# The prologue of a fused AdaLN-conditioned mixing and routed LoRA kernel: W's first blocks loaded and transposed earlier, small loads on other queues, the exponential table loaded later

## The chip, the cores and the metric

The kernel runs on one NeuronCore of one Trainium2 chip. The metric is the device time of one launch in microseconds (us), lower is better. The engines are named PE (TensorE, matmuls and transposes; PEld is its weight load), ACT (ScalarE), DVE (VectorE), POOL (GpSimd) and SP (SyncE, which here only issues DMAs). PEq, ACTq and SPq are the sequencers of these engines, which also issue DMAs.

## The reference, cut to what matters

```python
h = gelu(cond @ W0 + b0)                    # (128,128)
h = gelu(h @ W1 + b1)
att = softmax(h @ W2 + b2)                  # (128,8)
agg_w = einsum('bk,koi->boi', att, weight)  # a 32x32 mixing matrix per batch row
agg_b = att @ bias_k
y = einsum('boi,bih->boh', agg_w, x) + agg_b[:, :, None]      # x: (128,32,512)

result = y @ W_base.T + b_base              # W_base: (512,512)
ax = y @ A_w.T                              # A_w: (16,512)
probs = softmax(y @ router_w.T)             # router_w: (8,512)
mixed = einsum('bsr,erq,bse->bsq', ax, cores, probs)
out = x + result + 2 * mixed @ B_w.T
```

## The kernel before, in words

Everything is in float32, and the large products are made from two parts of each operand, a high part (rounded to the matmul's type) and a low part (the rest): high by high, high by low, low by high. In the code a trailing `_h` and `_l` are these parts. ACT makes most high parts (`high_x`, `high_w`, `high_u`), DVE and POOL the low ones (`low_x`, `low_w`, `low_u`).

The batch is cut into 32 tiles of 128 rows (4 batch rows times 32 channels). For each tile t, `product(t, h)` computes x W^T in two column halves of 280 and 256 columns: half 0 carries 256 columns of W and the 24 columns of A_w and the router, stored in `ar_sb` and transposed as `arT`. The result u is mixed by a block matrix made from the condition (`mix_first`, `mix_second`, with `A_h` and `A_l` from POOL and ACT), then the small columns go through the softmax and the experts (`z_transposes`, `core_pair`), and `tail` adds bias and low rank part.

Each engine executes its own list in the order in which it is written by hand; semaphores tie the lists together. The change touches the prologue, which runs once:

- SP issues the loads: cond, W0, W1, `ar_sb` (two loads), W's blocks 0 and 1 (`load_wb`, 256 KB each), x tiles 0 and 1, W's blocks 2 and 3, then sixteen loads of `x_re`. ACT issues b0, b1, W2, b2. POOL issues the mixing weights (`kwn`), `kbrep` and `bb_row`.
- PE transposes the condition, multiplies by W0 (`h1_ps`), waits for ACT's Gelu (`h1_ok`), multiplies by W1 (`h2_ps`). Between these it runs transposes of the identity that nothing reads (`keep_busy`, counts in `WARM`). Then come the transposes of W's blocks (`transposes_w`), of A_w and the router (L619), of x (`transposes_x`), the logits by W2 with b2 and the column sums (L629 to L631), the mixing weights (L636), and tile 0's first half product.
- ACT loads the Gelu table, computes `h1T` and `h2T`, loads the exponential's table by a dummy `exp_one`, copies arT, W's block 1 and x tile 0 as high parts, and computes `cexp`, the exponentials of the condition's softmax. W's block 0 gets its high part on DVE.
- DVE makes low parts, the negated maximum `cnmax`, `kwrep` (the mixing weights, replicated), the masked attention `att_t`, from which PE makes `attcol` and POOL the mixing matrices. Every later low part of the prologue is queued behind these on DVE.
- The half product (0,1) of the second column half waits for `wT_l_ok` to count four blocks: `low_w(3)` on DVE.

Of the kernel before, what the change touches and what calls it, by code (L numbers as in the profile page):

```python
# [8 lines left out]
ACT = mybir.ActivationFunctionType  # L9
AX_X = mybir.AxisListType.X  # L10

P = 128

WARM = {"first": 2, "start": 4, "condT": 3, "h1": 4, "h2": 1}


def adaln_ffn(nc, x, cond, W0, b0, W1, b1, W2, b2, weight, bias_k, W_base, b_base, A_w, B_w,
# [41 lines left out]
    with ExitStack() as ctx:  # L59
# [6 lines left out]
        def sem(name):  # L66
            return ctx.enter_context(nc.semaphore(name))
# [94 lines left out]
        kwrep_ps = banks[:, R1, 0:KO]  # L162
# [38 lines left out]
        def u_ps_of(t, h):  # L201
            return banks[:, u_bank(t, h), 0:COLS[h]]
# [11 lines left out]
        one_set, ones_set, zeros_set, w0_h_ok = sem("one_set"), sem("ones_set"), sem("zeros_set"), sem("w0_h_ok")  # L214
# [49 lines left out]
        def _(sp):  # L264
# [71 lines left out]
        def _(pool):  # L336
# [58 lines left out]
            pool.dma_start(kwn[:], weight.rearrange("(c k) o i one -> (k o) c (i one)", c=KCH)).then_inc(ld_kw, 16)  # L395
            pool.dma_start(kbrep[:], bias_k.unsqueeze(0).to_broadcast([SPT, KC, CH])).then_inc(ld_kb, 16)
# [83 lines left out]
        def _(pe):  # L480
            def product(t, h, c0=0, c1=DC):


                if c0 > 0:
                    pass
                elif t == 0:
                    pe.wait_ge(wT_l_ok, DC // 2 * (h + 1))
                    if h == 0:
                        pe.wait_ge(arT_l_ok, 1)
                elif t == 2:  # L490
                    pe.wait_ge(u_l_ok, u_no(0, h))
                elif t >= LATE:
                    if h == 0:
                        pe.wait_ge(u_l_ok, u_no(LATE - 1, t - LATE))
                    elif t == LATE:
                        pe.wait_ge(u_l_ok, u_no(LAST, 0))
                    else:
                        pe.wait_ge(final_half_ok, half_no(27, 1))
                elif t > 2:
                    pe.wait_ge(u_l_ok, u_no(t - 1, h))  # L500
                if c0 == 0 and h == 0 and t > 0:
                    wait_low_x(pe, t)
                for c in range(c0, c1):
                    if t == 0 and h == 0:
                        pe.wait_ge(xT_ld_ok, c // (DC // 2) + 1)
# [105 lines left out]
            keep_busy(WARM["h1"])  # L611
            pe.wait_ge(ld_w1, 16)
            pe.wait_ge(h1_ok, 1)
            pe.matmul(pz[:, 0:P], W1_sb[:], h1T[:], start=True, stop=True).then_inc(h2_ps, 1)
            keep_busy(WARM["h2"])
            transposes_w(0)
# [5 lines left out]
            transposes_w(1)  # L622
            transposes_x(0)
# [9 lines left out]
            pe.wait_ge(kw4_ok, 1)  # L633
            pe.wait_ge(arT_l_ok, 1)
            for c in range(KCH):
                last = pe.transpose(kwrep_ps[:, c * P:(c + 1) * P], kw4[:, c].rearrange("p s i -> p (s i)"), ident[:])  # L636
            last.then_inc(kwrep_ps_ok, 1)
# [4 lines left out]
            pe.wait_ge(kwrep_ok, 1)  # L642
# [4 lines left out]
            product(1, 0)  # L647
# [68 lines left out]
        def _(act):  # L716
# [69 lines left out]
            act.activation(h1T[:], pz[:, P:2 * P], ACT.Gelu, bias=b0_col[:, 0:1]).then_inc(h1_ok, 1)  # L786
            act.wait_ge(ld_b1, 16)
            act.wait_ge(h2_ps, 1)
            act.activation(h2T[:], pz[:, 0:P], ACT.Gelu, bias=b1_col[:, 0:1]).then_inc(h2_ok, 1)
            act.activation(exp_one[:], one[:], ACT.Exp)  # L790
# [3 lines left out]
            high_w(1)  # L794
            high_x(0)
# [75 lines left out]
        def _(dve):  # L871
# [76 lines left out]
            def low_w(c):  # L948
                if c == 0:
                    dve.wait_ge(w0_h_ok, 1)  # L950
                else:
                    dve.wait_ge(wT_h_ok, c)
# [23 lines left out]
            dve.wait_ge(wT_ps, 1)  # L976
            dve.tensor_copy(WT_h[:, :, 0, 0:P], w_banks[0].rearrange("p (k o) -> p k o", k=DC)).then_inc(w0_h_ok, 1)
            low_w(0)
            dve.wait_ge(arT_h_ok, 1)
# [6 lines left out]
            dve.wait_ge(kwrep_ps_ok, 1)  # L986
            dve.tensor_copy(kwrep[:].rearrange("p k o -> p (k o)"), kwrep_ps).then_inc(kwrep_ok, 1)
# [109 lines left out]
```

## Time and profile before

| | |
|---|---|
| median of 3 runs | 153.89 us (153.65 to 157.21) |
| the profiled execution's own time | 153.74 us |
| its span, first to last instruction | 151.9 us |
| PE busy | 147.5 us, 97% of the span |
| DVE busy | 132.2 us, 87% |
| POOL, ACT busy | 118.5 us, 77.8 us |
| tile 0's first half product in the chain | starts at 10.17 us |
| half product (0,1) in the chain | starts at 14.87 us |

The profiled execution's time is 1.84 us more than its span, and it lies 0.15 us under the median. Busy time of PE counts overlapping instructions once; where its matmuls stand back to back, one is 270 to 290 ns long in its row but the next begins some 120 to 130 ns after it.

### The profile page before, as it was taken

What the parts mean: (1) busy time and instruction counts of PE and PEld (TensorE: products, weight loads), DVE (VectorE), ACT (ScalarE), POOL (GpSimd) and SP (SyncE); (2) the same over time, 40 slices, a digit from 0 to 9 for tenths busy, and PEclk for the clock granted to TensorE, in tenths of its full rate; (3) what the DMA queues carried; (4) which work ended last, traced back from release to release, by engine and by line L of the source; (5) the groups of instructions that cost most, each with busy time, mean ns of one, the idle gap of its engine ahead of it and who ended that gap; (6) DMA issues with size and microseconds to landing.
All of it is one profiled execution on the core that took longest, in us unless ns stands there. A gap on an engine that the chain in (4) does not pass through costs nothing.

```text
span 151.9 us, 3635 instructions
## 1 busy us (share of the span) xinstructions
PE 147.5 (97%) x1161; PEld 144.9 (95%) x1161; DVE 132.2 (87%) x274; ACT 77.8 (51%) x237; POOL 118.5 (78%) x164
## 2 busy tenths in 40 slices
PE   7999999999999999999999999999999999999992
PEld 6899999899999999999999999999999999999981
DVE  4389979999999997999999999999999999877872
ACT  2567677554546272644446462726444464624441
POOL 7864787989898989898787879797887878796030
PEclk9999999999999999999999999999999999999999
DMA  3999943189999996858393927666343525030306
GB/s 73 272 280 185 192 77 141 52 262 199 240 268 235 304 236 222 214 172 243 108 274 110 254 91 227 192 203 217 138 138 107 173 73 188 19 139 4 138 30 246
DMA packets 27552, 26.34 MB, mean 173 GB/s; under 512 B 2756, under 2 KB 18884, under 8 KB 27534
## 3 DMA queue, kind: packets, MB, share of 16 engines
q1 hardware_dynamic: 26764, 25.87, 63.1%
q8 instruction: 9, 0.15, 0.5%
q0 software_dynamic: 192, 0.11, 0.4%
q10 hardware_dynamic: 578, 0.14, 0.4%
q14 instruction: 9, 0.07, 0.2%
HBM read 17.67 MB, written 8.39 MB: 171 GB/s over the span
## 4 chain that ended last, share of the span: by engine, by line
PE 92%; DVE 4%; issue 1%; ACT 1%; DVEq 0%; ACTq 0%
PE banks L507 59%; PE banks L518 15%; PE banks L575 5%; PE pz L556 2%; PE banks L584 2%; PE pz L564 2%; DVE z L917 2%; PE banks L589 1%; PE pz L565 1%; PE banks L602 1%; DVE u_l L873 1%; PE banks L596 1%; PE banks L549 1%; DVE tail_w L1029 0%; PE pz L610 0%
## 5 line engine op out<-in xcount | busy, mean ns | idle before, releaser
L507 PE MATMUL banks<-WT_h,xT_h 128*128 128x280 f32 (+1 forms) x256 | 75.1, 293 | 0.2 <-DVE u_l L873 0.2
L507 PE MATMUL banks<-WT_l,xT_h 128*128 128x280 f32 (+1 forms) x256 | 73.2, 286 | 0.0
L507 PE MATMUL banks<-WT_h,xT_l 128*128 128x280 f32 (+1 forms) x256 | 73.1, 286 | 0.0
L730 ACT ACTIVATE u_h<-banks 128x280 fp32r<-128x280 f32 (+1 forms) x64 | 25.2, 393 | 47.0 <-PE banks L507 46.7
L507 PEld LDWEIGHTS banks<-WT_h,xT_h 128*128 128x128 f32 x256 | 48.1, 188 | 0.5 <-DVE u_l L873 0.3
L507 PEld LDWEIGHTS banks<-WT_l,xT_h 128*128 128x128 f32 x256 | 48.2, 188 | 0.0
L507 PEld LDWEIGHTS banks<-WT_h,xT_l 128*128 128x128 f32 x256 | 48.1, 188 | 0.0
L339 POOL TENSOR_TENSOR xT_l<-xT,xT_h 128x512 fp32r<-128x512 f32 x29 | 37.7, 1299 | 2.6 <-ACT xT_h L724 0.4
L882 DVE STREAM_TRANSPOSE xT<-x_re 128x512 f32<-128x512 f32 x30 | 33.2, 1106 | 0.3 <-issue 0.3
L873 DVE TENSOR_TENSOR u_l<-banks,u_h 128x280 fp32r<-128x280 f32 (+1 forms) x64 | 27.5, 430 | 5.8 <-ACT u_h L730 5.2
L917 DVE SCALAR_TENSOR_TENSOR z<-small,rinv,eprob 128x128 f32<-128x128 f32 x32 | 25.1, 824 | 1.6
L345 POOL TENSOR_TENSOR term<-kwrep,attcol 128x512 f32<-128x512 f32 x16 | 16.8, 1051 | 4.0 <-ACT attcol L803 2.8
L724 ACT ACTIVATE xT_h<-xT 128x512 fp32r<-128x512 f32 x30 | 18.7, 625 | 1.6 <-DVE xT L882 1.6
L379 POOL TENSOR_TENSOR A_l<-ablk,A_h 128x256 fp32r<-128x256 f32 x16 | 11.9, 745 | 9.4 <-ACT A_h L735 9.0
L518 PE MATMUL banks<-u_h,A_h 128*128 128x280 f32 (+1 forms) x64 | 18.4, 288 | 0.0
L518 PE MATMUL banks<-u_h,A_l 128*128 128x280 f32 (+1 forms) x64 | 18.3, 286 | 0.0
L518 PE MATMUL banks<-u_l,A_h 128*128 128x280 f32 (+1 forms) x64 | 18.2, 285 | 0.0
L935 DVE TENSOR_TENSOR out_sb<-banks,x_sb 128x512 f32<-128x512 f32 x26 | 17.6, 677 | 0.0
L741 ACT ACTIVATE eprob<-small,nmax 128x8 f32<-128x8 f32 x32 | 9.4, 295 | 9.5 <-DVE nmax L909 9.5
L575 PE MATMUL banks<-tail_w,tail_s 128*128 128x256 f32 x64 | 13.1, 286 | 0.0
L349 POOL TENSOR_TENSOR term<-term 128x256 f32<-128x256 f32 x16 | 11.8, 739 | 1.3
L518 PEld LDWEIGHTS banks<-u_h,A_h 128*128 128x128 f32 x64 | 12.1, 189 | 0.0
(131 smaller groups left out, 204.5 us busy)
## 6 DMA issues: line engine op xcount, KB each, us to landing
x_sb<-in_x_dram SPq DMA_DIRECT2D x32, 256.0 KB, 3.5
out_dram<-out_sb SPq DMA_DIRECT2D x31, 256.0 KB, 2.3
x_re<-in_x_dram SPq DMA_DIRECT2D x60, 128.0 KB, 5.2
Wb_sb<-in_L_ffn_W_base_dram SPq DMA_DIRECT2D x4, 256.0 KB, 4.1
W_sb<-in_L_cond_W_dram SPq DMA_DIRECT2D x2, 64.0 KB, 2.5
out_dram<-out_sb ACTq DMA_DIRECT2D x1, 128.0 KB, 1.9
out_dram<-out_sb SPq DMA_DIRECT2D x1, 128.0 KB, 2.0
cond_sb<-in_cond_dram SPq DMA_DIRECT2D x1, 64.0 KB, 2.2
```

The source lines that it names most:

```text
L339: pool.tensor_tensor(xT_l[:, t % TBUFS], xT[:, t % 2], xT_h[:, t % TBUFS].bitcast(F32), ALU.subtract).then_inc(xT_lp_ok, 1)
L345: pool.tensor_tensor(term[:], kwrep[:].unsqueeze(1).to_broadcast([P, 2, KC, CH]), attcol[:, 2 * p:2 * p + 2, :].unsqueeze(3).to_broadcast( ...
L379: pool.tensor_tensor(A_l[:, p % ABUFS].rearrange("p n t -> p (n t)"), ablk[:].rearrange("p n s o -> p (n s o)"), A_h[:, p % ABUFS].rearran ...
L507: last = pe.matmul(u_ps_of(t, h), a[:, t % TBUFS, c, :], w[:, c, h, 0:COLS[h]], start=(c == 0 and n == 0), stop=(c == DC - 1 and n == 2))
L518: last = pe.matmul(banks[:, bank, 0:COLS[h]], left[:, a, n, :], right[:, t % UBUFS, h, 0:COLS[h]], start=(m == 0), stop=(m == 2))
L575: last = pe.matmul(banks[:, bank, 0:OH], tail_s[:, t // 2 % 2, t % 2, :], tail_w[:, h * OH:(h + 1) * OH], start=False, stop=True, skip_gro ...
L724: act.activation(xT_h[:, t % TBUFS], xT_ps_of(t) if t < EARLY else xT[:, t % 2], ACT.Copy).then_inc(xT_h_ok, 1)
L730: act.activation(u_h[:, t % UBUFS, h, 0:COLS[h]], u_ps_of(t, h), ACT.Copy).then_inc(u_h_ok, 1)
L873: return dve.tensor_tensor(out_, whole, high.bitcast(F32), ALU.subtract)
L882: dve.transpose(xT[:, t % 2].rearrange("p c (s i) -> p c s i", s=SPT), x_re[:, slot:slot + SPT].rearrange("p s (d c) -> p c s d", c=DC)).t ...
L917: dve.scalar_tensor_tensor(out=z[:, n], in0=small[:, n, 0:R].unsqueeze(1).to_broadcast([P, E, R]), scalar=rinv[:, n:n + 1], in1=eprob[:, n ...
L935: dve.tensor_tensor(out_sb[:, t % OBUFS, :].rearrange("p (h o) -> p h o", h=2), banks[:, t % 4:r1_bank(t) + 1:r1_bank(t) - t % 4, 0:OH], x ...
```

## The change

- W1, A_w and the router are loaded by ACT's queue instead of SP's, so W's block 0 is the third load of SP instead of the sixth. W2 and b2 are loaded by POOL's queue, behind `kwn`, instead of ACT's.
- PE transposes W's block 0 between the two products of the condition's layers, and block 1 right after the second, then the mixing weights, x tile 0, A_w with the router, and the logits. `WARM` loses three of the four identity transposes after the first layer and the one after the second.
- The mixing weights' transposes go to bank 2 instead of the bank of arT, and DVE copies them earlier.
- The high part of W's block 0 moves from DVE to ACT, between the two Gelus.
- ACT loads the exponential's table behind block 1, x tile 0 and arT.
- The half products (0,0) and (1,0) run in another order of their 12 matmuls: four high by high, four high by low, four low by high (`high_first`), with a wait ahead of each group, and the other products are left as they were.

Cut to its core:

```diff
-WARM = {"first": 2, "start": 4, "condT": 3, "h1": 4, "h2": 1}
+WARM = {"first": 2, "start": 4, "condT": 3, "h1": 1}
...
-        kwrep_ps = banks[:, R1, 0:KO]
+        kwrep_ps = banks[:, 2, 0:KO]
...
@@ SP
             sp.dma_start(cond_sb[:], cond).then_inc(ld_cond, 16)
             sp.dma_start(W0_sb[:], W0).then_inc(ld_w0, 16)
-            sp.dma_start(W1_sb[:], W1).then_inc(ld_w1, 16)
-            sp.dma_start(ar_sb[0:R, :], A_w).then_inc(ld_ar, 16)
-            sp.dma_start(ar_sb[R:SM, :], router_w).then_inc(ld_ar, 16)
             load_wb(0)
...
@@ POOL, behind kwn
+            pool.dma_start(W2_sb[:], W2).then_inc(ld_w2, 16)
+            pool.dma_start(b2_row[:], b2.unsqueeze(0)).then_inc(ld_b2, 16)
...
@@ PE
+            def high_first(t):
+                pe.wait_ge(xT_h_ok, t + 1)
+                if t == 0:
+                    pe.wait_ge(wT_h_ok, OB // 2)
+                    pe.wait_ge(arT_h_ok, 1)
+                for c in range(DC):
+                    pe.matmul(u_ps_of(t, 0), xT_h[:, t, c, :], WT_h[:, c, 0, 0:COLS[0]], start=(c == 0), stop=False)
+                if t == 0:
+                    pe.wait_ge(wT_l_ok, OB // 2)
+                    pe.wait_ge(arT_l_ok, 1)
+                for c in range(DC):
+                    pe.matmul(u_ps_of(t, 0), xT_h[:, t, c, :], WT_l[:, c, 0, 0:COLS[0]], start=False, stop=False)
+                for c in range(DC):
+                    pe.wait_ge(xT_ld_ok, c // (DC // 2) + 1 if t == 0 else t + 2)
+                    last = pe.matmul(u_ps_of(t, 0), xT_l[:, t, c, :], WT_h[:, c, 0, 0:COLS[0]],
+                                     start=False, stop=(c == DC - 1))
+                last.then_inc(u_ps, 1)
...
-            transposes_x(1)
-            product(0, 0)
+            transposes_x(1)
+            high_first(0)
+            pe.wait_ge(kwrep_ok, 1)
             transposes_w(2)
...
-            product(1, 0)
+            high_first(1)
...
@@ ACT
             act.dma_start(b0_col[:], b0.unsqueeze(1)).then_inc(ld_b0, 16)
+            act.dma_start(W1_sb[:], W1).then_inc(ld_w1, 16)
             act.dma_start(b1_col[:], b1.unsqueeze(1)).then_inc(ld_b1, 16)
-            act.dma_start(W2_sb[:], W2).then_inc(ld_w2, 16)
-            act.dma_start(b2_row[:], b2.unsqueeze(0)).then_inc(ld_b2, 16)
+            act.dma_start(ar_sb[0:R, :], A_w).then_inc(ld_ar, 16)
+            act.dma_start(ar_sb[R:SM, :], router_w).then_inc(ld_ar, 16)
...
@@ DVE
             dve.tensor_reduce(wsum_a[:], ar_sb[:], AX_X, ALU.add).then_inc(wsum_a_ok, 1)
-            dve.wait_ge(wT_ps, 1)
-            dve.tensor_copy(WT_h[:, :, 0, 0:P], w_banks[0]...).then_inc(w0_h_ok, 1)
             low_w(0)
+            dve.wait_ge(kwrep_ps_ok, 1)
+            dve.tensor_copy(kwrep[:]..., kwrep_ps).then_inc(kwrep_ok, 1)
+            low_w(1)
             dve.wait_ge(arT_h_ok, 1)
             low(WT_l[:, :, 0, OH:OH + SM], arT...).then_inc(arT_l_ok, 1)
-            low_w(1)
             low_x(0)
```

On PE, from the identity transposes behind the condition's first product to the last step ahead of tile 0's first half product, the list before reads (pz holds the condition's products, banks the other results):

```order
L584 MATMUL banks<-ident 128x128 x4
L614 MATMUL pz<-h1T,W_sb 128x128
L584 MATMUL banks<-ident 128x128
L589 MATMUL banks<-ident,Wb_sb 128x128 x4
L619 MATMUL banks<-ident,ar_sb 128x24 x4
L589 MATMUL banks<-ident,Wb_sb 128x128 x4
L596 MATMUL banks<-ident,x_sb 128x128 x4
L629 MATMUL pz<-W_sb,h2T 128x8
L630 MATMUL pz<-b_row,ones_row 128x8
L631 MATMUL pz<-ident,wsum_a 128x24
L636 MATMUL banks<-ident,kw 128x128 x2
L596 MATMUL banks<-ident,x_sb 128x128 x4
```

The same stretch of the changed kernel, with the first group of the product behind it:

```order
L597 MATMUL banks<-ident 128x128
L602 MATMUL banks<-ident,Wb_sb 128x128 x4
L628 MATMUL pz<-h1T,W_sb 128x128
L602 MATMUL banks<-ident,Wb_sb 128x128 x4
L632 MATMUL banks<-ident,kw 128x128 x2
L609 MATMUL banks<-ident,x_sb 128x128 x4
L637 MATMUL banks<-ident,ar_sb 128x24 x4
L645 MATMUL pz<-W_sb,h2T 128x8
L646 MATMUL pz<-b_row,ones_row 128x8
L647 MATMUL pz<-ident,wsum_a 128x24
L609 MATMUL banks<-ident,x_sb 128x128 x4
L513 MATMUL banks<-WT_h,xT_h 128x280 x4
```

Four identity transposes are gone, a block of W stands ahead of the second layer's product, and the mixing weights stand ahead of x and arT.

On ACT, from the Gelu's table to the exponentials of the condition, before:

```order
L783 ACT_TABLE_LOAD
L783 ACTIVATE gelu_one<-one 128x1
L786 ACTIVATE h1T<-pz,b_col 128x128
L789 ACTIVATE h2T<-pz,b_col 128x128
L790 ACT_TABLE_LOAD
L790 ACTIVATE exp_one<-one 128x1
L792 ACTIVATE WT_h<-banks 128x4x24
L757 ACTIVATE WT_h<-banks 128x4x128
L724 ACTIVATE xT_h<-banks 128x512
L797 ACTIVATE cexp,csum<-pz,cnmax 128x8
```

and in the changed kernel:

```order
L795 ACT_TABLE_LOAD
L795 ACTIVATE gelu_one<-one 128x1
L798 ACTIVATE h1T<-pz,b_col 128x128
L768 ACTIVATE WT_h<-banks 128x4x128
L802 ACTIVATE h2T<-pz,b_col 128x128
L768 ACTIVATE WT_h<-banks 128x4x128
L735 ACTIVATE xT_h<-banks 128x512
L806 ACTIVATE WT_h<-banks 128x4x24
L808 ACT_TABLE_LOAD
L808 ACTIVATE exp_one<-one 128x1
L810 ACTIVATE cexp,csum<-pz,cnmax 128x8
```

The second table load now stands directly ahead of the condition's exponentials, with one more block copy (128x4x128) ahead of it.

On POOL, from the first load to the copy of the mixing weights that PE transposes, before:

```order
L395 DMA kwn<-in_L_cond_weight_dram 128x2x32
L396 DMA kbrep<-in_L_cond_bias_k_dram 32x1x32
L397 DMA bb_row<-in_L_ffn_b_base_dram 1x16x32
L398 MEMSET core_h 128x96
L399 MEMSET core_hl 128x96
L400 MEMSET tail_w 128x512
L402 MEMSET tail_s 32x512
L405 COPY kw<-kwn 128x256
```

and in the changed kernel:

```order
L392 DMA kwn<-in_L_cond_weight_dram 128x2x32
L393 DMA W_sb<-in_L_cond_W_dram 128x8
L394 DMA b_row<-in_L_cond_b_dram 1x8x1
L395 DMA kbrep<-in_L_cond_bias_k_dram 32x1x32
L396 DMA bb_row<-in_L_ffn_b_base_dram 1x16x32
L397 MEMSET core_h 128x96
L398 MEMSET core_hl 128x96
L399 MEMSET tail_w 128x512
L401 MEMSET tail_s 32x512
L404 COPY kw<-kwn 128x256
```

Two more DMAs stand ahead of the copy.

## Rows read from the trace of the kernel before

**Rows 1.** The page: PE's busy time and share, and the granted clock in 40 slices.

```profile
PE 147.5 (97%) x1161; PEld 144.9 (95%) x1161; DVE 132.2 (87%) x274; ACT 77.8 (51%) x237; POOL 118.5 (78%) x164
...
PEclk9999999999999999999999999999999999999999
```

**Rows 2.** The chain that ended last, 0 to 20 us: start, length, what.

```profile
4.75 0.85 PE banks L584 x4
5.60 0.53 PE pz L614 x2
...
6.34 0.55 PE banks L589 x4
6.89 0.59 PE banks L619 x4
7.48 0.68 PE banks L589 x4
8.16 0.48 PE banks L596 x4
8.64 0.12 PE pz L629 x2
...
9.31 0.37 PE banks L636 x2
...
10.17 1.61 PE banks L507 x12
...
14.87 1.62 PE banks L507 x12
```

**Rows 3.** SP's queue, 0 to 26 us: start, length, issue.

```profile
1.66 0.43 SPq L280 DMA_DIRECT2D W_sb<-in_L_cond_W_dram  x1
...
3.01 0.83 SPq L266 DMA_DIRECT2D Wb_sb<-in_L_ffn_W_base_dram  x2
```

**Rows 4.** DMAs of 3.0 to 3.3 us: the last number is us from issue to landing.

```profile
Wb_sb<-in_L_ffn_W_base_dram SPq DMA_DIRECT2D x1, 256.0 KB, 2.8
```

**Rows 5.** ACT's instructions, 0 to 24 us, with idle time ahead and its releaser.

```profile
2.16 0.54 ACTq L781 DMA_DIRECT2D b_row<-in_L_cond_b_dram  x1
2.73 1.28 ACT L783 ACT_TABLE_LOAD   x1 [2.73 <-issue]
...
4.85 0.37 ACT L786 ACTIVATE h1T<-pz,b_col 128x128 f32<-128x128 f32 x1 [0.62 <-PE pz L610]
...
6.61 1.28 ACT L790 ACT_TABLE_LOAD   x1
7.91 0.20 ACT L790 ACTIVATE exp_one<-one 128x1 f32<-128x1 f32 x1
8.02 0.23 ACT L792 ACTIVATE WT_h<-banks 128x96 fp32r<-128x96 f32 x1
8.19 0.60 ACT L757 ACTIVATE WT_h<-banks 128x512 fp32r<-128x512 f32 x1
8.69 0.59 ACT L724 ACTIVATE xT_h<-banks 128x512 fp32r<-128x512 f32 x1
10.28 0.27 ACT L797 ACTIVATE cexp<-pz,cnmax 128x8 f32<-128x8 f32 x1 [1.00 <-DVE cnmax L985]
```

**Rows 6.** POOL's instructions, 0 to 26 us.

```profile
3.20 0.53 POOL L397 DMA_DIRECT2D bb_row<-in_L_ffn_b_base_dram  x1
...
5.14 0.40 POOL L405 COPY kw<-kwn 128x256 f32<-128x256 f32 x1
...
8.41 0.60 POOL L418 DMA_DIRECT2D cores_sb<-in_L_ffn_cores_dram  x1 [0.29 <-POOL bb_hl L415]
```

**Rows 7.** DVE's instructions, 0 to 26 us.

```profile
10.87 0.48 DVE L992 SCALAR_TENSOR_TENSOR att_t<-cexp,crinv,tmask 128x256 f32<-128x256 f32 x1
...
13.21 1.30 DVE L873 TENSOR_TENSOR WT_l<-banks,WT_h 128x512 fp32r<-128x512 f32 x2
...
22.76 0.42 DVE L873 TENSOR_TENSOR u_l<-banks,u_h 128x256 fp32r<-128x256 f32 x1 [0.30 <-ACT u_h L730]
```

More of the change, by code:

```diff
@@ L212, in adaln_ffn @@
         rows_back, tail_rows = sem("rows_back"), sem("tail_rows")
-        one_set, ones_set, zeros_set, w0_h_ok = sem("one_set"), sem("ones_set"), sem("zeros_set"), sem("w0_h_ok")
+        one_set, ones_set, zeros_set = sem("one_set"), sem("ones_set"), sem("zeros_set")
         warm_set = sem("warm_set")
@@ L486, in product @@
                 elif t == 0:
-                    pe.wait_ge(wT_l_ok, DC // 2 * (h + 1))
-                    if h == 0:
-                        pe.wait_ge(arT_l_ok, 1)
+                    pe.wait_ge(wT_l_ok, OB)
                 elif t == 2:
@@ L503, in product @@
                 for c in range(c0, c1):
-                    if t == 0 and h == 0:
-                        pe.wait_ge(xT_ld_ok, c // (DC // 2) + 1)
                     for n, (a, w) in enumerate(((xT_h, WT_h), (xT_h, WT_l), (xT_l, WT_h))):
@@ L611, in _ @@
             keep_busy(WARM["h1"])
+            transposes_w(0)
             pe.wait_ge(ld_w1, 16)
@@ L614, in _ @@
             pe.matmul(pz[:, 0:P], W1_sb[:], h1T[:], start=True, stop=True).then_inc(h2_ps, 1)
-            keep_busy(WARM["h2"])
-            transposes_w(0)
+            transposes_w(1)
+            pe.wait_ge(kw4_ok, 1)
+            for c in range(KCH):
+                last = pe.transpose(kwrep_ps[:, c * P:(c + 1) * P], kw4[:, c].rearrange("p s i -> p (s i)"), ident[:])
+            last.then_inc(kwrep_ps_ok, 1)
+            transposes_x(0)
             pe.wait_ge(ld_ar, 32)
@@ L621, in _ @@
             last.then_inc(arT_ps, 1)
-            transposes_w(1)
-            transposes_x(0)
             pe.wait_ge(ld_w2, 16)
@@ L632, in _ @@
                       start=True, stop=True).then_inc(clog_ps, 1)
[L633 to L637, printed above, removed]
             transposes_x(1)
-            product(0, 0)
+            high_first(0)
+            pe.wait_ge(kwrep_ok, 1)
             transposes_w(2)
             pe.wait_ge(sel_ok, 1)
-            pe.wait_ge(kwrep_ok, 1)
             pe.wait_ge(att_t_ok, 1)
@@ L786, in _ @@
             act.activation(h1T[:], pz[:, P:2 * P], ACT.Gelu, bias=b0_col[:, 0:1]).then_inc(h1_ok, 1)
+            high_w(0)
             act.wait_ge(ld_b1, 16)
@@ L789, in _ @@
             act.activation(h2T[:], pz[:, 0:P], ACT.Gelu, bias=b1_col[:, 0:1]).then_inc(h2_ok, 1)
-            act.activation(exp_one[:], one[:], ACT.Exp)
+            high_w(1)
+            high_x(0)
             act.wait_ge(arT_ps, 1)
@@ L793, in _ @@
                            ACT.Copy).then_inc(arT_h_ok, 1)
-            high_w(1)
-            high_x(0)
+            act.activation(exp_one[:], one[:], ACT.Exp)
             act.wait_ge(cnmax_ok, 1)
@@ L948, in low_w @@
             def low_w(c):
[L949 to L952, printed above, removed]
+                dve.wait_ge(wT_h_ok, c + 1)
                 cols = slice(c % 2 * P, (c % 2 + 1) * P)
@@ L975, in _ @@
             dve.tensor_reduce(wsum_a[:], ar_sb[:], AX_X, ALU.add).then_inc(wsum_a_ok, 1)
-            dve.wait_ge(wT_ps, 1)
-            dve.tensor_copy(WT_h[:, :, 0, 0:P], w_banks[0].rearrange("p (k o) -> p k o", k=DC)).then_inc(w0_h_ok, 1)
             low_w(0)
+            dve.wait_ge(kwrep_ps_ok, 1)
+            dve.tensor_copy(kwrep[:].rearrange("p k o -> p (k o)"), kwrep_ps).then_inc(kwrep_ok, 1)
+            low_w(1)
             dve.wait_ge(arT_h_ok, 1)
@@ L985, in _ @@
             dve.tensor_reduce(cnmax[:], pz[:, P:P + KC], AX_X, ALU.max, negate=True).then_inc(cnmax_ok, 1)
-            dve.wait_ge(kwrep_ps_ok, 1)
-            dve.tensor_copy(kwrep[:].rearrange("p k o -> p (k o)"), kwrep_ps).then_inc(kwrep_ok, 1)
             dve.wait_ge(cexp_ok, 1)
```

## The prediction

> **What bounds the kernel now.** I read the page first. PE is busy for 97% of the span and its granted clock shows no dip in any of the 40 slices [rows 1], so whatever the change gives must shorten PE's list or close a gap in it. From tile 2 on nothing is edited. The question is therefore how much earlier PE reaches the point where the steady loop starts, and whether the rest of the prologue follows it.
>
> Second I read the chain of waits over the first 20 us [rows 2]. It stays on PE almost without a break: from 4.75 us, where the identity transposes behind the condition's first layer start, to 10.17 us, where tile 0's first half product starts, twelve groups follow each other and no other engine stands between. That stretch is 5.42 us long, and the change rewrites it. The reader should also look at the speed of one and the same operation. Four identity transposes take 0.85 us there, 0.21 us each, and four transposes of x a few microseconds later take 0.48 us, 0.12 us each. The row of the granted clock reads the same for both, so I take the speed from the durations alone: somewhere around 6.5 us PE becomes nearly twice as fast. A step moved ahead of this point costs the slow price.
>
> Third I read the other engines' lists in the same stretch. ACT computes the condition's exponentials `cexp` at 10.28 us after a wait of 1.00 us for the maximum [rows 5]. DVE makes `att_t` at 10.87 us and the low parts of W's blocks 2 and 3 from 13.21 to 14.51 us [rows 7], and half product (0,1), which needs them, starts at 14.87 us [rows 2]. So DVE is only 0.36 us ahead of PE there. That is the second limit: PE can't run away from DVE by more than this unless DVE too gets earlier.
>
> **The change part by part.**
>
> *Fillers and order on PE.* Four identity transposes go, 0.85 for four [rows 2]: minus 0.85. W's block 0 moves ahead of the second layer's product, into the slow stretch. At the slow price its four transposes cost 0.85 us instead of the 0.55 us that they took: plus 0.30. The other groups (second layer 0.53, block 1 0.68, mixing weights 0.37, x 0.48, arT 0.59, the logits' three steps from 8.64 to 9.31, the second x like the first, 0.48) keep their lengths. New length 5.42 - 0.85 + 0.30 = 4.87 us, so the product would start at 4.75 + 4.87 = 9.62 us, 0.55 us earlier. The 0.68 of block 1 and the 0.37 of the mixing weights may hold some 0.1 us of handover each, compared with 0.12 a transpose; without it the gain is 0.75. I take 0.55, the sum of the rows as they stand.
>
> *Block 0's load.* SP has it third, at 1.66 us, where W1's load stood, instead of at 3.01 us [rows 3]. It landed 2.8 us after its issue [rows 4]. The same distance gives 4.46 us. PE wants it at 4.75 + 0.21 = 4.96 us. It is covered by 0.5 us. The other bound is that it lands where it landed before, 3.01 + 2.8 = 5.81 us: then PE waits 0.85 us. I take 0 because the issue is what moved, and keep 0.85 for the range. All later loads of SP move up with it by 1.35 us, and none of them was waited for in the rows of the chain.
>
> *ACT's queue.* It issues five loads instead of four. At the dearest price there, 0.54 [rows 5], the Gelu table load starts at about 3.27 instead of 2.73 us and ends at 4.55, and the dummy Gelu at 4.75; `h1T` started at 4.85 us, after 0.62 us of waiting for PE [rows 5]. Cost zero, covered by that wait with 0.1 us left. Behind `h1T` stands a new wait, for block 0's transposes. Queued behind it on ACT is `h2T`, for which the whole condition waits. Block 0 is transposed by 5.81, its copy takes 0.5 us to the next start (8.19 to 8.69 [rows 5]), so ACT is free at about 6.4; the second layer's product ends at 4.75 + 0.21 + 0.85 + 0.53 = 6.34. Cost 0 to 0.1 us, and none of it reaches PE, which has block 1, the mixing weights, x and arT to transpose before it wants `h2T`.
>
> *POOL's queue.* Two more DMAs stand ahead of the copy `kw`. The nearest rows are 0.60 for 128 short rows and 0.53 for one row [rows 6], so the copy moves from 5.14 to 6.27 us and ends at 6.67. PE now wants it at 6.34 + 0.68 = 7.02 us, where before it came at 9.31. Covered by 0.35 us; at twice the price of the two DMAs PE would wait 0.8 us, and less than zero is not possible, since nothing goes from POOL's list. I take 0: both prices are rows of the same queue.
>
> *DVE.* The copy of block 0's high part goes to ACT, and `kwrep` moves forward. Both lie ahead of `cnmax`, in a stretch where DVE waits; no gain of their own.
>
> *The exponential's table.* Before, it was loaded right behind `h2T` at 6.61 us, and `cexp` waited for another engine anyway. Now it stands between arT's copy and `cexp`. PE finishes x tile 0 at 7.02 + 0.37 + 0.48 = 7.87 and arT at 8.46 us. ACT: copy of x until 8.45, arT's copy to about 8.65 (0.17 from start to start), table 1.30, dummy 0.11 [rows 5]: `cexp` at about 10.1 instead of 10.28 us. If block 1 and the mixing weights shed their 0.2, it is 9.9. The maximum is ready before: the logits end at 8.46 + 0.67 = 9.13, and DVE needs one low part of x behind arT. So the table load takes the place of the wait for the maximum, and the DVE list behind `cexp` moves up by 0.2 to 0.4 us, I take 0.3, which is less than PE's 0.55.
>
> The sets of tables have a page in the Trainium skill ("ScalarE: Activation LUTs", section "What ACT_TABLE_LOAD costs"): a switch costs a load of about 1.28 us and a drain of about 1.38 us more. The trace has 1.28 for the load and the next instruction 1.30 us after its start, with `h2T` ended right ahead of it at 6.60; no such drain is to be seen [rows 5]. By the row `cexp` comes at 10.1, by the page at 11.4.
>
> *The order high first.* The twelve matmuls are the same ones. It helps only where a low part is late: with arT copied at 8.65, its low part, then x's two halves at 0.3 to 0.4 us each are done at about 9.6 us, when PE starts. Zero.
>
> *What is late next.* PE alone would start (0,1) at 14.87 - 0.55 = 14.32. DVE ends the low part of block 3 at 14.51 - 0.3 = 14.2 [rows 7], and a handover of about 0.1 brings PE to 14.3. The two limits meet. Further on, the low part of u at 22.76 us waited 0.30 us for ACT and PE [rows 7], and this leads into the chain of z and the first expert product; it moves with PE. From there everything moves by the same amount. POOL was idle ahead of its first mixing product, waiting for the attention's column from ACT, and its two extra DMAs go into that idle time.
>
> The sum: 153.74 (the profiled execution, span 151.9 with 1.84 around it) - 0.55 = **153.2 us**. Against the median, 0.15 us higher, the same sum gives 153.3; I keep 153.2.
>
> **The rivals.**
>
> *A new wait eats the gain.* The copy of the mixing weights or block 0 comes later than PE wants it, or the exponentials don't get earlier. For it: three handovers now have covers of only 0.1 to 0.5 us where they had none to keep. The bound of block 0 is 0.85 us, of the mixing weights 0.8. With half of one the time is 153.2 + 0.4 = 153.6, with the whole 154.05. Against it: each cover is positive by the rows.
>
> *PE stays slow for longer; this one is slower than before.* The place is the stretch from 6.34 us to the first product. Before, PE worked without a break from 1.1 us until it sped up. Now there is less work in the list, the fillers that bridged the Gelu are gone, and any wait for block 0 stands just ahead of the point of change. If PE does the 24 instructions from block 1 to the second x (4 + 2 + 4 + 4 + 6 + 4, each product of the condition counted as two passes) at 0.21 instead of 0.12 us, that is 24 x 0.09 = 2.2 us, and DVE, behind it, can't make it up. Time 153.2 + 2.2 = 155.4. It decides from about a quarter of that, where the gain is gone. Against it: the list has no hole by my sum, so PE is as continuously busy as before. The Trainium skill's page "TensorE: Matmul & The Clock Gate", section "What's actually happening", says that the engine starts throttled and that sustained activity releases it; by that rule the removed fillers are no loss as long as real work stands in their place, and a hole is.
>
> *The table switch costs what the page says.* Were `cexp` late by a drain of the size of the load, 1.3 us (a row's length), DVE's list would be 1.0 us late instead of 0.3 early, and (0,1) would start at 14.51 + 1.0 + 0.1 = 15.6 instead of 14.87: time 153.74 + 0.75 = 154.5. The load before shows none of it.
>
> *More comes out.* The handovers of 0.2 us vanish and DVE follows, since `cexp` also gets earlier: gain 0.75 to 1.0, time 152.7 to 153.0.
>
> **How the numbers follow.** The forecast, 153.2 within 0.25, has 0.56. A new wait (153.4 to 154.1) has 0.22, PE slow for longer 0.07, the table 0.03, more gain 0.12. The range reaches from 152.6, below the larger gain, to 154.4, which holds the new waits whole and the beginnings of the two slow cases. About 2% (3.1 us) is what a measurement of this kernel can tell from no change. No case but an extreme of the slow PE reaches it, and one of the three runs shown was 157.21, so I leave 0.03 for slower, 0.02 for faster, 0.95 within.
>
> **What would show it.** In the profile after, tile 0's first half product should start at about 9.6 us, block 0's transposes at 5.0 with no wait for its load, four of them lasting 0.85 us; the mixing weights' transposes without a wait; `cexp` at 10.1 directly behind the dummy exponential; (0,1) at 14.3; and PE without idle time until the expert product near 27 us. The prediction is wrong if the span moves by more or less than what PE has won at (0,1), if PE waits for block 0 or for the copy of the mixing weights, or if transposes behind 6.5 us still take 0.2 us each.

## The result, and the profile after

The changed kernel takes 154.82 us (median of 7, 154.57 to 158.23), the kernel before 153.89: the ratio is 1.0061, with a 95% interval of 1.0042 to 1.0079. It is slower by 0.9 us, which is clear of the noise but under 1%, where 0.55 to 0.7 us less was forecast. Medians here count every execution, while the ratios leave out those more than 1.5% above the fastest of the same kernel, of which both kernels have some near 157 us. The profiled execution of the changed kernel took 154.61 us, with a span of 152.8 us against 151.9.

PE first. These are the first matmuls of the half products (0,0), (0,1) and (3,0) in the kernel before, in the timeline (start, length; the timeline gives the start of the instruction, the chain of [rows 2] the end of the piece ahead of it, so its 10.17 is 9.99 here):

```profile
9.99 0.37 PE L507 MATMUL banks<-WT_h,xT_h 128*128 128x280 f32 x1
...
14.80 0.40 PE L507 MATMUL banks<-WT_h,xT_h 128*128 128x256 f32 x1
...
22.60 0.38 PE L507 MATMUL banks<-WT_h,xT_h 128*128 128x280 f32 x1
```

And the timeline of the changed kernel from the one filler behind the first layer to the same places, with idle time ahead and what ended it:

```profile
4.48 0.38 PE L597 MATMUL banks<-ident 128*128 128x128 f32 x1
5.56 0.75 PE L602 MATMUL banks<-ident,Wb_sb 128*128 128x128 f32 x4 [0.70 <-DMA Wb_sb<-in_L_ffn_W_base_dram]
6.15 0.39 PE L628 MATMUL pz<-h1T,W_sb 128*128 128x128 f32 x2
6.41 0.75 PE L602 MATMUL banks<-ident,Wb_sb 128*128 128x128 f32 x4
7.42 0.44 PE L632 MATMUL banks<-ident,kw 128*128 128x128 f32 x2 [0.26 <-POOL kw L404]
...
10.24 0.75 PE L513 MATMUL banks<-WT_h,xT_h 128*128 128x280 f32 x4
...
15.07 0.39 PE L502 MATMUL banks<-WT_h,xT_h 128*128 128x256 f32 x1
...
23.48 0.37 PE L502 MATMUL banks<-WT_h,xT_h 128*128 128x280 f32 x1 [0.37 <-POOL xT_l L336]
```

Three waits stand where [rows 2] had none: for block 0 (0.70), for the mixing weights (0.26), and for POOL's low part of x tile 3 (0.37). Start against start, PE is 0.25 us late at (0,0), 0.27 at (0,1) and 0.88 at (3,0); the span is 0.9 us longer. So a quarter of the loss lies on PE's own stretch and two thirds (0.61) arise between (0,1) and (3,0), where nothing of PE's list was edited. All of the 0.61 stands at the last of the three waits: the matmul ahead of it starts 0.03 us before (3,0) in the kernel before and 0.64 us before it in the changed one.

POOL, whose rows answer to [rows 6]:

```profile
6.97 0.40 POOL L404 COPY kw<-kwn 128x256 f32<-128x256 f32 x1 [0.79 <-DMA kwn<-in_L_cond_weight_dram]
9.07 0.39 POOL L408 TENSOR_TENSOR kbblk<-kbrep,skmask 32x128 f32<-32x128 f32 x1 [1.70 <-DMA kbrep<-in_L_cond_bias_k_dram]
...
12.44 1.52 POOL L419 DMA_DIRECT2D Bw_sb<-in_L_ffn_B_w_dram  x2
13.97 1.06 POOL L342 TENSOR_TENSOR term<-kwrep,attcol 128x512 f32<-128x512 f32 x1
...
22.06 1.28 POOL L336 TENSOR_TENSOR xT_l<-xT,xT_h 128x512 fp32r<-128x512 f32 x1
```

The same two steps in the kernel before:

```profile
13.31 1.05 POOL L345 TENSOR_TENSOR term<-kwrep,attcol 128x512 f32<-128x512 f32 x1 [2.78 <-ACT attcol L803]
...
21.03 1.29 POOL L339 TENSOR_TENSOR xT_l<-xT,xT_h 128x512 fp32r<-128x512 f32 x1
```

Before, POOL had been idle for 2.78 us when the attention column came. Now it comes to its first mixing product at 13.97 us straight from issuing B_w's DMAs, 0.55 us after the column is there (ACT, next fence, 13.04 + 0.38). Its low part of x tile 3 starts 1.03 us later (0.66 of it is there at the first mixing product, and 0.33 more comes from the step L361 in between, 0.94 us long instead of 0.61), and that used up the 0.28 us between its end (21.03 + 1.29 = 22.32) and PE's start at 22.60.

The chain that ended last says the same. In the kernel before it stays on PE over the 20 us of [rows 2]. In the changed kernel it runs from POOL's load of b_base through POOL's list and reaches PE only at (3,0):

```profile
4.32 5.15 DMA bb_row<-in_L_ffn_b_base_dram
...
13.97 1.07 POOL term L342
...
22.06 1.28 POOL xT_l L336
...
23.48 1.80 PE banks L502 x12
```


ACT, which answers to [rows 5]:

```profile
9.24 1.28 ACT L808 ACT_TABLE_LOAD   x1
10.53 0.20 ACT L808 ACTIVATE exp_one<-one 128x1 f32<-128x1 f32 x1
10.64 0.25 ACT L810 ACTIVATE cexp<-pz,cnmax 128x8 f32<-128x8 f32 x1
...
13.04 0.38 ACT L816 ACTIVATE attcol<-banks 128x256 f32<-128x256 f32 x1
```

`cexp` comes at 10.64 us, directly behind the table load, 0.36 us later than before. Last the loads, where all of this begins. The last number is us from issue to landing, first in the kernel before:

```profile
kwn<-in_L_cond_weight_dram POOLq DMA_DIRECT2D x1, 32.0 KB, 3.0
...
kbrep<-in_L_cond_bias_k_dram POOLq DMA_DIRECT2D x1, 4.0 KB, 2.6
...
bb_row<-in_L_ffn_b_base_dram POOLq DMA_DIRECT2D x1, 2.0 KB, 2.8
```

and in the changed kernel (the whole run's issues, and W's block 0 in the window of its issue, which answers to [rows 4]):

```profile
kwn<-in_L_cond_weight_dram POOLq DMA_DIRECT2D x1, 32.0 KB, 5.1
...
kbrep<-in_L_cond_bias_k_dram POOLq DMA_DIRECT2D x1, 4.0 KB, 5.3
...
bb_row<-in_L_ffn_b_base_dram POOLq DMA_DIRECT2D x1, 2.0 KB, 5.2
...
Wb_sb<-in_L_ffn_W_base_dram SPq DMA_DIRECT2D x1, 256.0 KB, 3.9
```

A load of 4 KB takes twice as long to land as before.

### The profile page after: what moved, and what is told of

Read it like the earlier page. It is cut to its first block, busy times and chain, and to the rows that moved or that the text cites. A ratio compares the mean times of both kernels' runs of the same rounds, so it can differ in the third digit from the quotient of the medians.

```text
span 152.8 us, 3628 instructions
## 1 busy us (share of the span) xinstructions
PE 147.1 (96%) x1157; PEld 143.8 (94%) x1157; DVE 131.9 (86%) x273; ACT 78.4 (51%) x238; POOL 119.8 (78%) x166
## 4 chain that ended last, share of the span: by engine, by line
PE 78%; POOL 10%; DMA 3%; issue 3%; DVE 3%; ACT 1%; POOLq 0%; DVEq 0%; ACTq 0%
PE banks L502 54%; PE banks L531 15%; PE banks L588 5%; DMA bb_row<-in_L_ffn_b_base_dram 3%; PE pz L569 2%; PE pz L577 2%; POOL term L342 1%; PE pz L578 1%; POOL term L346 1%; POOL bb_hl L414 1%; POOL xT_l L336 1%; POOL Bw_sb L419 1%; POOL ablk L361 1%; POOL term L352 1%; POOL kwn L392 1%
## 5 line engine op out<-in xcount | busy, mean ns | idle before, releaser
L502 PE MATMUL banks<-WT_h,xT_h 128*128 128x256 f32 (+1 forms) x248 | 72.6, 293 | 0.5 <-POOL xT_l L336 0.4
L502 PE MATMUL banks<-WT_l,xT_h 128*128 128x256 f32 (+1 forms) x248 | 70.8, 286 | 0.0
L502 PE MATMUL banks<-WT_h,xT_l 128*128 128x256 f32 (+1 forms) x248 | 70.7, 285 | 0.0
L502 PEld LDWEIGHTS banks<-WT_h,xT_h 128*128 128x128 f32 x248 | 46.6, 188 | 1.1 <-issue 0.6
L502 PEld LDWEIGHTS banks<-WT_l,xT_h 128*128 128x128 f32 x248 | 46.7, 188 | 0.0
L502 PEld LDWEIGHTS banks<-WT_h,xT_l 128*128 128x128 f32 x248 | 46.6, 188 | 0.0
```

## The experiments

Twelve runs were made, the last of them the changed kernel again. The letters of the theories are those of the expectations. A: the wide loads, moved up, slow the small ones, and POOL starts late. B: the loss is made ahead of 15 us and POOL only follows. C: the new order with the table load on the path costs the time. D: a hole in PE's work sometimes puts its speed-up off.

**POOL's three late DMAs moved ahead** of the steps that wait for kbrep and b_base:

```diff
             pool.tensor_copy(kw4[:], ...).then_inc(kw4_ok, 1)
+            pool.dma_start(cores_sb[:], ...).then_inc(ld_cores, 16)
+            for n in range(2):
+                pool.dma_start(Bw_sb[:, :, n, :], ...).then_inc(ld_bw, 16)
...
-            pool.dma_start(cores_sb[:], ...)   (and B_w's two, behind bb_l_ok)
```

> The changed kernel with one move on POOL: the three DMAs that it issues for the experts' cores and B_w stand ahead of the steps that wait for kbrep and b_base, not behind them. Theory A (POOL sets the end: its list reaches the first mixing product at 13.97 us, 0.55 us after the attention column is there, and PE then waits 0.37 us for POOL's low part of x tile 3 at 23.48 us): POOL starts mixing at about 13.5 us, half product (3,0) starts at 22.9 to 23.0 instead of 23.48, and the time falls by about 0.5 us, to about 154.3. Theory B (what was lost was lost on PE, ACT and DVE before 15 us, and POOL only follows): mixing may start earlier, the time stays at 154.8.

Measured: 154.99 us, 1.0061 of before (1.0038 to 1.0084). POOL now waited 2.88 us for the attention column, and PE never for POOL, but the column itself came late in the profiled execution (155.11 us). Four transposes of x were still slow there:

```profile
8.33 1.06 PE L609 MATMUL banks<-ident,x_sb 128*128 128x128 f32 x4
```

against 7.70 and 0.65 in the first profile of the changed kernel. POOL was early, as A has it, and the median did not move; the fastest execution fell from 154.57 to 154.10. This is what brought up theory D.

**The old loads, the new order:**

```diff
+            sp.dma_start(W1_sb[:], W1); A_w and router_w behind it   (SP, as before)
-            pool: W2, b2;  act: W1, A_w, router_w                    (back to ACT: W2, b2)
```

> The changed kernel with every load on the queue and in the place of the kernel before; the new order on PE, ACT and DVE stays. Theory A (the loads of SP, moved up by 1.35 us, slow the small loads, which start POOL late): kwn, kbrep and b_base land 2.6 to 3.0 us after issue as before, POOL is ready long before the attention column, PE doesn't wait at (3,0); block 0 lands at 5.8 us, so PE waits 0.9 us for it instead of 0.7, but no longer for the mixing weights: about 154.3 us. Theory C (the new order itself, with the table load on the path, costs the time): 154.8 or more.

Measured: 154.72 us, ratio 1.0047 (1.0022 to 1.0072). The times fall into two groups, six from 153.73 to 154.41 and five from 155.03 to 155.65, and one stands alone at 158.47. The small loads landed as before (kbrep 3.0 us after issue). The profile is of the slower group:

```profile
6.26 1.14 PE L603 MATMUL banks<-ident,Wb_sb 128*128 128x128 f32 x4 [1.32 <-DMA Wb_sb<-in_L_ffn_W_base_dram]
...
8.90 1.06 PE L610 MATMUL banks<-ident,x_sb 128*128 128x128 f32 x4
```

PE stood idle for 1.32 us and did its transposes at the slow speed until about 10 us. C is not supported: with the old loads the new order reaches 153.73.

**The new loads, the old order:**

```diff
-            sp: W1, A_w, router_w;  act: W2, b2
+            act: W1, A_w, router_w; pool: W2, b2                     (kernel before otherwise)
```

> The kernel before with only its loads moved, as the change moves them; PE, ACT and DVE keep the old order and all fillers. Theory A: the small loads land 4 to 5 us after issue, router_w at about 7 us, so DVE starts its low parts 0.7 us late, and POOL reaches the first mixing product at 13.9 us instead of 13.3: slower than before, 154.5 to 154.9 us. Theory C: as fast as the kernel before, 153.9.

Measured: 154.91 us, ratio 1.0073 (1.0051 to 1.0095). The loads alone make the kernel before as slow as the whole change does. In its profile PE waited 1.04 us for router_w at 7.51 us, and the granted clock then fell; the columns are busy times, then the clock, DMA share and GB/s:

```profile
5.00:10.00 5.00, 3.95 (x24) 3.50 (x22) 2.33 (x5) 2.93 (x6) 1.84 (x6) 0.84 1.08 317
10.00:20.00 10.00, 10.00 (x59) 9.60 (x59) 6.99 (x17) 5.15 (x13) 6.81 (x11) 0.74 1.23 193
```

A mean of 0.74 over ten microseconds is a stretch at the lower level, 1.2 GHz, and the rest at 2.4. That execution took 157.41 us, and this is one way to come near 157. No execution near the median of 154.91 was profiled, so how the loads cost 1 us there, by PE's wait for router_w or by POOL, this run leaves open: in its profile POOL was ready 2.44 us before the attention column.

**The exponential's table at its old place:**

```diff
             act.activation(h2T[:], ...).then_inc(h2_ok, 1)
+            act.activation(exp_one[:], one[:], ACT.Exp)
...
-            act.activation(exp_one[:], one[:], ACT.Exp)              (behind arT's copy)
```

> The changed kernel with the exponential's table loaded right behind h2T again. Theory C (the table load ahead of the condition's exponentials costs time): cexp comes at about 10.2 instead of 10.64 us and the time falls by 0.4 us or more. Theory A: cexp may come earlier, but POOL can't start mixing before 13.97 us, so the time changes by less than 0.2 us.

Measured: 155.96 us, ratio 1.01 (1.0052 to 1.0149), no faster, with 154.70 as the fastest; nothing of C's 0.4 us is to be seen. `cexp` came at 10.62 us, after 1.06 us of waiting for DVE's maximum: the table load had only stood where that wait was. A's bound of 0.2 us is not confirmed either. In the profiled execution (156.84 us) b_base landed 7.3 us after its issue and POOL reached its first mixing product at 16.18 us, 2.5 us after the column, and PE waited for it:

```profile
11.80 0.60 POOL L412 CAST bb_hl<-bb_row 1x512 fp32r<-1x512 f32 x1 [1.36 <-DMA bb_row<-in_L_ffn_b_base_dram]
```

```profile
21.44 0.37 PE L531 MATMUL banks<-u_h,A_h 128*128 128x280 f32 x1 [0.86 <-POOL A_l L376]
...
25.67 0.37 PE L502 MATMUL banks<-WT_h,xT_h 128*128 128x280 f32 x1 [1.17 <-POOL xT_l L336]
```

So the landing of b_base varies by 2 us between executions. PE was fast here from block 0 on, and (0,1) started at 15.29 us, 0.22 later than in the first profile; (3,0) started 3.07 us later than in the kernel before, and this execution took 3.10 us more than the one profiled there. So a second way to come near 157 is POOL alone, by the path of theory A, without any loss of PE's speed.

**POOL's DMAs ahead and six fillers** ahead of block 0:

```diff
-WARM = {"first": 2, "start": 4, "condT": 3, "h1": 1}
+WARM = {"first": 2, "start": 4, "condT": 3, "h1": 6}
```

> The changed kernel with POOL's three late DMAs moved ahead (as in the run on POOL's list) and with six identity transposes instead of one ahead of block 0's transposes, so that PE is not idle while block 0 lands (0.3 to 0.7 us of wait in the profiles of the changed order). Theory D (a hole in PE's work just ahead of its speed-up sometimes puts the speed-up off: transposes of x still took 0.21 us each at 8.5 us in the run on POOL's list, 0.12 us in the profile of the changed kernel): PE is fast from about 6.5 us, x's transposes take 0.12 to 0.15 us each, the times lie close together and the median is 154.1 to 154.4. Theory A alone (only late small loads count): no better than that run, 155.0, or worse by up to 0.5 us for the five fillers.

Measured: 154.33 us (153.97 to 155.0, 12 executions), ratio 1.0037 (1.0021 to 1.0053). No execution near 157, and a profile with x's transposes at the fast speed, in the chain of waits:

```profile
7.80 0.49 PE banks L609 x4
...
15.14 1.68 PE banks L502 x12
```

and half product (3,0), in the timeline, without a wait:

```profile
22.93 0.38 PE L502 MATMUL banks<-WT_h,xT_h 128*128 128x280 f32 x1
```

Half product (0,1) starts 0.07 us later than in the first profile of the changed kernel (15.07), (3,0) 0.55 us earlier (23.48), and this execution took 154.06 us against 154.61, 0.55 less. POOL's first mixing product started at 13.52 us, after waiting for ACT. So the 0.55 us are POOL's: theory B is out. What is left against the kernel before, 0.32 us, is what PE is late at (3,0), 0.33. The run doesn't tell which of its two edits made the times lie close together, since the edit on POOL takes away the lateness seen in the run with the table at its old place and the fillers the hole.

**The kernel before without its fillers:**

```diff
-WARM = {"first": 2, "start": 4, "condT": 3, "h1": 4, "h2": 1}
+WARM = {"first": 2, "start": 4, "condT": 3, "h1": 1, "h2": 0}
```

> The kernel before without the four identity transposes that the change removes (three behind the first layer, one behind the second); nothing else is moved. By the sum in the prediction, a filler costs 0.21 us where nothing waits: PE would reach the first product up to 0.5 us earlier, 153.4. Theory D: PE now stands idle for about 0.4 us while ACT computes the first Gelu and again for block 0, so its speed-up comes late in some executions: a spread of over 1 us between executions and a median of 154.2 or more.

Measured: 157.44 us, six executions, five of them from 156.53 to 158.04 and one of 153.63. Beside it the kernel before stayed between 153.49 and 154.39 in 26. In the timeline PE is idle for 0.40 us:

```profile
5.33 0.77 PE L614 MATMUL pz<-h1T,W_sb 128*128 128x128 f32 x2 [0.40 <-ACT h1T L786]
```

and the chain shows it slow until about 16 us:

```profile
11.65 0.85 PE banks L596 x4
12.51 2.80 PE banks L507 x12
15.30 0.85 PE banks L589 x4
...
16.70 0.47 PE banks L589 x4
```

The half product that takes 1.61 us in [rows 2] takes 2.80 here. The granted clock of this profile reads 1.00 throughout, as that of [rows 1] does over its own slow start, so only the durations tell: 0.21 us a transpose is the lower of two speeds, 0.12 the higher. PE had the same order as before, only four useless transposes fewer and a hole of 0.40 us. So these transposes are worth 3.6 us in the median, and in the one execution profiled the slow stretch of PE is where the time goes, since (0,1) starts at 18.89 us in the chain, 4.02 later than in [rows 2], and the execution took 157.78 us, 4.04 more than the one profiled before: this much of D is shown, and it is larger than expected. Whether the hole or the missing work counts is not separated, and the size of a hole doesn't decide by itself. By the durations, PE was fast from block 0's transposes on behind holes of 0.70 us (first profile of the changed kernel), 0.71 (its second) and 1.08 (the run in which the wide loads wait), and still slow at 8.3 to 8.9 us behind holes of 0.29 (POOL's DMAs ahead) and 1.32 (the old loads). It fits what the Trainium skill says on its page "TensorE: Matmul & The Clock Gate" (section "What's actually happening"), that the throttled clock is the default and sustained activity releases it, at a point that varies from run to run.

**The old loads and six fillers** (the kernel of the old loads, with the same edit of WARM as above):

> The changed kernel with the loads of the kernel before and with six identity transposes instead of one ahead of block 0's transposes, which bridge the wait for it (1.32 us in the run with the old loads alone). Theory D: the second, slower group of that run's times (155.0 to 155.7) is gone and the median falls from 154.7 to its faster group, 153.7 to 154.2. Without D: 154.7, as with one filler, since the fillers only fill a wait.

Measured: 154.30 us, ratio 1.0024 (1.0008 to 1.004), eleven executions from 153.75 to 154.70 and one of 156.23. The second group is gone and the profile shows x's transposes fast, 0.48 us for four at 8.04 us. The median is a little above the expected span. POOL was early both here and in the run with the old loads, so this pair shows D without theory A: the fillers take away the slower group.

**The wide loads wait for cond:**

```diff
             sp.dma_start(W0_sb[:], W0).then_inc(ld_w0, 16)
+            sp.wait_ge(ld_cond, 16)
             load_wb(0)
```

> The changed kernel with one wait more on SP: the loads of W's blocks, x and x_re start only when cond has landed, at about 3.0 us instead of 1.66, which is where they started in the kernel before. Queues and orders are those of the changed kernel. Theory A (the early wide loads slow the small ones): kwn lands 3 to 3.6 us after issue instead of 5.1, kbrep and b_base by 7.5 us, router_w by 5.5 us instead of 7.05; POOL is ready before the attention column. PE waits 0.5 us longer for block 0, so the time is 154.6 to 155.2, not better. If the small loads land as late as before the wait, their new queues are to blame and not the wide loads.

Measured: 154.94 us, ratio 1.0063 (1.0037 to 1.0089). The queues and orders are the changed ones, and the small loads are quick again:

```profile
kwn<-in_L_cond_weight_dram POOLq DMA_DIRECT2D x1, 32.0 KB, 2.6
...
kbrep<-in_L_cond_bias_k_dram POOLq DMA_DIRECT2D x1, 4.0 KB, 3.3
...
bb_row<-in_L_ffn_b_base_dram POOLq DMA_DIRECT2D x1, 2.0 KB, 2.8
```

POOL waited 1.87 us for the attention column instead of being late for it, and PE waited 1.08 us for block 0 instead of 0.70. So it is the early wide loads, not the new queues, that slow the small ones: the first step of A is shown, by one profile here and six of each kind over all runs (last section). The Trainium skill ("DMA: Bandwidth & Descriptors", section "Queues, rings and completion order") says that each DMA engine goes round its queues packet by packet and drains a whole packet before it switches. The late landings are compatible with that, but no view here shows the order of the packets, so why the small loads are slowed stays open.

**Only block 0 early, three fillers, POOL's DMAs ahead:**

```diff
             load_wb(0)
+            sp.wait_ge(ld_cond, 16)
             load_wb(1)
...
-WARM = {..., "h1": 1}
+WARM = {..., "h1": 3}
```

> The changed kernel with three edits: only W's block 0 is loaded early, and the other wide loads start when cond has landed (about 3.0 us); three identity transposes instead of one stand ahead of block 0's transposes; POOL's three late DMAs stand ahead of the steps that wait for kbrep and b_base. Theories A and D together: small loads land 3 to 3.6 us after issue, block 0 at about 4.7 us, PE has no hole and is fast from about 6.5 us, the first half product starts at 9.8 to 10.0 us, and the time is 153.4 to 153.8. If one block is enough to slow the small loads, or if the table load ahead of the condition's exponentials binds by itself, it stays at 154.2 or more.

Measured: 155.34 us (153.75 to 156.58), ratio 1.0049 (1.0014 to 1.0084). This missed, on both theories: b_base still landed 5.7 us after its issue, though `kwn` took only 3.6. PE was fast by 6.6 us, then waited for x tile 0, and the granted clock fell soon after, to a mean of 0.66 from 10 to 15 us, which is mostly the level of 1.2 GHz:

```profile
8.24 0.75 PE L610 MATMUL banks<-ident,x_sb 128*128 128x128 f32 x4 [0.72 <-DMA x_sb<-in_x_dram]
```

```profile
10.00:15.00 5.00, 5.00 (x28) 4.91 (x29) 2.83 (x11) 2.99 (x7) 1.86 (x2) 0.66 1.25 176
```

Fillers in one place don't help against a hole in another: holding the other loads back had opened it.

**The same with four fillers and POOL's low part of x earlier:**

```diff
-            mixing_terms(1)
-            pool.wait_ge(mixed_ok, 2)
+            mixing_products(1)
+            pool.wait_ge(half_ok, 2)
             low_x(3)
             pool.wait_ge(xT_lp_ok, 1)
+            mixing_sums(1)
+            pool.wait_ge(mixed_ok, 2)
             mixing_blocks(1)
```

> As the run with one early block, but with four identity transposes instead of three, and on POOL the low part of x tile 3 one step earlier, between the second pair's products and its sums. If POOL still sets half product (3,0), this gains 0.2 us or more over the run with one early block; if not, it is the same or 0.2 us slower for the filler.

Measured: 155.31 us, ratio 1.0092 (1.0057 to 1.0127), the same median, with the same hole (0.81 us). Inconclusive for POOL, since the clock covers it.

**POOL's low part of x earlier in the kernel before** (the same edit alone):

> The kernel before with one move on POOL: the low part of x tile 3 stands between the second pair's products and its sums instead of behind the sums. In the trace of before it ended at 22.32 us and PE began the half product (3,0) that needs it at 22.60. If that cover of 0.28 us was real, nothing changes: 153.8 within 0.15. If POOL binds in most executions, it is faster by 0.2 us or more.

Measured: 153.86 us, ratio 1.0003 (0.9989 to 1.0017), as expected. The cover of 0.28 us at half product (3,0) is real in the kernel before.

**The changed kernel once more:**

> The changed kernel once more, unchanged, beside the others. Theory D: its PE speeds up at another time than in the first profile in some executions, so the times spread over 154.3 to 155.5, and in this profile the transposes of x take 0.12 us each or 0.21, with the time higher where they take 0.21. Theory A alone: all executions within 0.3 us of 154.7.

Measured: 155.43 us, ratio 1.0099 (1.0064 to 1.0134), eight executions: 154.60, 154.80, 154.94, 155.35, 155.51, 156.72, 158.16, 158.47. The spread that D expects is there, and larger, but a late b_base gives a spread too, as the run with the table at its old place shows, and none of the long executions was profiled. The profiled execution, 154.60 us, was one with fast transposes, and repeats the first profile to 0.02 us at POOL's wait:

```profile
23.46 0.37 PE L502 MATMUL banks<-WT_h,xT_h 128*128 128x280 f32 x1 [0.37 <-POOL xT_l L336]
```

No kernel of the study beats the kernel before.

## Why the prediction was wrong

*Where the 1.4 us went.* For the profiled execution the sum said 153.2 and 154.61 came. In the timeline (0,0) should have started at 9.99 - 0.55 = 9.44 us and started at 10.24, 0.80 late; (0,1) is 0.82 late against the forecast; and (3,0), where the forecast was 22.60 - 0.55 = 22.05, started at 23.48, 1.43 late. So two steps failed: PE's stretch ahead of (0,0), by 0.80, and "everything moves by the same amount" behind (0,1), by 0.61, which is POOL.

*The sum on PE.* The four fillers went, as said. But block 0 was taken to land 2.8 us after its issue because it had done so before; it landed after 3.9, and PE waited for it. The bound kept for the range, a landing at 5.81 us, held: PE went on at 5.56. This was the step that failed first: a landing time was carried to another moment, when other loads were in flight.

From start to start, against the terms of the sum, the filler and the wait behind it took 1.08 us instead of 0.21 (plus 0.87). Block 0 took 0.59 instead of 0.85 and the second layer's product 0.26 instead of 0.53 (together minus 0.53), since PE was fast by then, earlier than in the kernel before; the sum had both at the slow price. Block 1 with the wait for the mixing weights took 1.01 instead of 0.68 (plus 0.33), and the five groups behind it 2.82 instead of 2.59 (plus 0.23, handovers that no run explains). That is 0.90 more in all, and the stretch began 0.06 earlier. That PE sped up early was luck, and without it (0,0) would have been later still.

*The mixing weights.* POOL's two DMAs cost 0.59 and 0.54 us, as priced. The copy still started at 6.97 us and not at 6.27, because `kwn` landed 5.1 us after its issue instead of 3.0; PE waited 0.26 us. It is the same failed step, on another queue.

*POOL after that.* "Its two extra DMAs go into that idle time" failed: only they were counted, not the late landing of kbrep and b_base behind them. POOL waited 1.70 us for kbrep, b_base landed 0.4 us after that, and two steps on it and three DMAs are queued behind, so the idle 2.78 us became a delay of 0.55. What was late next, the low part of x tile 3 with 0.28 us of cover, was in the trace and was not read. The run with POOL's DMAs ahead and fillers puts this term at 0.55 us in the profiled executions, and in the execution with b_base later still (3,0) came 2.6 us later behind (0,1) than in the kernel before.

*The table.* That the load takes the place of the wait for the maximum was right, and so was its price: 1.29 us from start to start, with no sign of the drain that the prediction cites. `cexp` came 0.36 us late instead of 0.2 to 0.4 early because PE's transposes of x and arT came late. The run with the table at its old place shows no gain.

*The speed of PE.* This was a rival at 0.07 with a price of 2.2 us. Its mechanism is real: with the old loads, where POOL is early, it makes the slower of two groups of times, and without the fillers the kernel before loses 3.6 us. How often it strikes the changed kernel isn't shown. Of fifteen executions seven took over 155.2 us, while the kernel before did so in two of the 34 beside them, but of the four profiled executions with these loads and this list on PE (two of the changed kernel itself, one with the table moved, one with POOL's DMAs moved), only the last had PE slow, at 155.11 us, and the one over 155.2 had it fast and owed its time to POOL. The reason given against the rival, that PE has no hole, fell with block 0's landing. Some of the fillers' value, not only their 0.21 us each of cost, belonged in the sum.

*Range and chances.* 154.82 lies above the upper end of 154.4. The rivals were summed one at a time; in fact the late loads drove PE's waits and the holes in its work together, and a third cost, POOL's, that was no rival. "Within 2%" was the likeliest and is what came.

## What to carry to other kernels

A load's time to landing belongs to the moment of its issue: when wide loads are moved ahead of small ones, price the small ones again, on every queue, and follow each to the engine whose list waits for it. Idle time on an engine is cover only up to its next wait, so look for the smallest cover further down its list. Before removing a filler on PE, ask what keeps it busy until it has sped up; four useless transposes of 0.2 us were worth 3.6 us here.

## What the runs showed of the hardware

- POOL's loads of 2 to 32 KB (`kwn`, kbrep, b_base) landed 2.6 to 3.3 us after issue in the six profiles in which the wide loads on SP's queue start at 3.0 us, and 4.7 to 6.2 us (once 7.3) in the six in which these start at 1.66 us. With only block 0 at 1.66 us, `kwn` took 3.6 and 3.8 us and b_base 5.7 and 6.3.
- Four transposes fewer and a hole of 0.40 us in PE's work during the prologue went with PE at the lower speed until about 16 us in the profiled execution, and cost 3.6 us in the median. Holes of 0.70, 0.71 and 1.08 us in other profiles did not put the speed-up off.
- Holes of 0.7 to 1.0 us just after PE had sped up were followed by a fall of the granted clock to a mean of 0.66 to 0.74 over the next five to ten microseconds, in three profiles, while PE was busy without a break.
- The row of the granted clock reads 1.00 over a slow start; it showed only the falls that came later.
